# Carrying softmax shares with the sorted rows, and summing expert results into the residual by accumulating gathers

### Which function is being tuned?

```python
# B=16, S=256, D=256 -> 4096 tokens; E=64 experts, F=64 hidden, K=4 per token
def ffn(x):                                   # used twice, around attention
    logits = flat @ router_w
    scores = softmax(logits)
    _, topk_idx = top_k(logits + router_bias, K)
    topk = take_along_axis(scores, topk_idx)
    topk = topk / topk.sum(-1, keepdims=True) # shares of the 4 chosen experts
    comb = zeros((n, E)).at[arange(n)[:, None], topk_idx].set(topk)
    g = silu(einsum('nd,edf->nef', flat, wg))
    u = einsum('nd,edf->nef', flat, wu)
    routed = einsum('ne,nef,efd->nd', comb, g * u, wd)
    sg = silu(einsum('nd,sdh->nsh', flat, swg))
    su = einsum('nd,sdh->nsh', flat, swu)
    return routed + einsum('nsh,shd->nd', sg * su, swd)

x = x + 0.5 * ffn(layernorm(x))
x = x + attention(layernorm(x))               # 16 heads, 8 kv heads, causal
x = x + 0.5 * ffn(layernorm(x))
```

### What was edited?

In the first layer the rows carry four softmax shares where they carried four result positions. The shares are now computed group by group in routing (a tanh form of the exponential in place of `Exp`), before the group's rows are scattered. In `experts`, VectorE picks a row's share out of the row's four, and the gate product is multiplied by it. Attention's gathers add the rows straight to `x_res` by the DMA's own addition; the VectorE additions and the `yk` buffers go. The four gathers of one tile add to the same place, so each waits for the one before it to land, and GpSimd issues them in four portions over a stage. All blocks are opened with `no_gpsimd_drain=True`. The second layer keeps its own way.

```diff
 # route_and_shared
-        block = m.stack.enter_context(nc.Block())
+        block = m.stack.enter_context(nc.Block(no_gpsimd_drain=True))   # in all four functions
...
+                if first_layer:
+                    pool.wait_ge(shared_out, g + 1)
                 pool.wait_ge(rows_ready, g + 1)
...
+            def shift_group(g):
+                its = chosen[:, :, g * GT:(g + 1) * GT]
+                link(nc.vector.tensor_reduce(best[:, 0:GT], its.rearrange("p k t -> p t k"), AX.X, ALU.max))
+                nc.vector.tensor_tensor(its, its, best[:, 0:GT].unsqueeze(1).broadcast_to([P, K, GT]),
+                                        ALU.subtract).then_inc(routed, 1)
+            def share_group(g):
+                th, tot_g = ex[:, :, g * GT:(g + 1) * GT], tot[:, 0:GT]
+                v.wait_ge(ex_done, g + 1)
+                link(nc.vector.tensor_scalar(under, th, -1.0, 1.0, ALU.mult, ALU.add))
+                link(nc.vector.reciprocal(under, under))
+                link(nc.vector.scalar_tensor_tensor(th, th, 1.0, under, ALU.add, ALU.mult))
+                link(nc.vector.tensor_reduce(tot_g, th.rearrange("p k t -> p t k"), AX.X, ALU.add))
+                link(nc.vector.tensor_scalar(tot_g, tot_g, 2.0, None, ALU.mult))
+                link(nc.vector.reciprocal(tot_g, tot_g))
+                nc.vector.tensor_tensor(xn[:, g * GT:(g + 1) * GT, D + K:XW].rearrange("p t k -> p k t"), th,
+                                        tot_g.unsqueeze(1).broadcast_to([P, K, GT]), ALU.mult).then_inc(shared_out, 1)
...
-                nc.vector.tensor_copy(xn[:, :, D + K:XW], st.result_rows[:, :, :])
...
                     gate(g, 1)
                     take_logits(g)
+                    shift_group(g)
...
                     gate(g, 2)
+                    share_group(g)
                     take_rows(g)
...
-            shift_logits()
+            if late:
+                shift_logits()
-            shares()
+            if late:
+                shares()
...
+            def tangents(g):
+                act.wait_ge(routed, g + 1)
+                its = slice(g * GT, (g + 1) * GT)
+                nc.scalar.activation(ex[:, :, its], chosen[:, :, its], ACT.Tanh, scale=0.5).then_inc(ex_done, 1)
...
                 silu(g, 1)
+                if first_layer:
+                    tangents(g)
...
-            exponentials()
+            if late:
+                exponentials()
 # experts
             def take_x(s):
                 if s >= 4:
                     pool.wait_ge(xT_done, s - 4 + 3)
+                    pool.wait_ge(share_link, 3 * (s - 4) + 2)
...
+                if real(p) and not scatters:
+                    v.wait_ge(silu_done, p + 3)
+                    v.wait_ge(share_link, 3 * p + 3)
+                    for j in range(2):
+                        last = nc.vector.scalar_tensor_tensor(h[b][:, j, :], sg[b][:, j, :], share[q][:, j:j + 1],
+                                                              p_u[b][:, j * P + F:(j + 1) * P], ALU.mult, ALU.mult)
+                    last.then_inc(h_done, 1)
...
+            def shares(s, q):
+                if real(s) and not scatters:
+                    b = q % 2
+                    v.wait_ge(x_in[q], (s - q) * 4 + 16)
+                    nc.vector.tensor_tensor(ours[b][:, :, :], xt[q][:, :, D:D + K],
+                                            st.tag[:, ds(2 * s, 2)].unsqueeze(2).broadcast_to([P, 2, K]),
+                                            ALU.is_equal).then_inc(share_link, 1)
+                    v.wait_ge(share_link, 3 * s + 1)
+                    nc.vector.tensor_tensor(ours[b][:, :, :], ours[b][:, :, :], xt[q][:, :, D + K:XW], ALU.mult).then_inc(share_link, 1)
+                    v.wait_ge(share_link, 3 * s + 2)
+                    nc.vector.tensor_reduce(share[q][:, :], ours[b][:, :, :], AX.X, ALU.add).then_inc(share_link, 1)
...
-                gate(s - 1, 1)
+                gate(s - 1, 1, (q + 3) % 4)
+                shares(s, q)
...
 # attention
-            def take(b, par, ks):
+            def take(b, par, k):
                 if there(b):
...
+                    for j in range(TB):
+                        t = TB * b + j
+                        wait(pool, got[TB * par + j], (b // 2 * K + k) * 16)
+                        pool.indirect_dma_start(X[:, t * D:(t + 1) * D], None, io.results[0:NX * P, :],
+                                                bass.IndirectOffsetOnAxis(ap=st.rows[:, k, t:t + 1], axis=0),
+                                                compute_op=ALU.add).then_inc(got[TB * par + j], 16)
             def stage(s, par):
-                take(s + 3, 1 - par, (0, 1, 2))
+                take(s + 3, 1 - par, 0)
                 add_turned(s + 1, 0)
                 first_rest(s + 1, 0)
+                take(s + 3, 1 - par, 1)
                 add_turned(s + 1, 1)
-                take(s + 3, 1 - par, (3,))
                 third_parts(s + 1, 0)
                 first_rest(s + 1, 1)
+                take(s + 3, 1 - par, 2)
                 third_parts(s + 1, 1)
                 root(s + 2)
                 place_v(s + 1, 1 - par)
+                take(s + 3, 1 - par, 3)
...
-            def combine(b, par, ks):
...
-                            nc.vector.scalar_tensor_tensor(X[:, ds(t * D, D)], yk[TB * par + j][:, k, :], st.comb_t(t, k),
-                                                           X[:, ds(t * D, D)], ALU.mult, ALU.add).then_inc(combined, 1)
-            def summed(b):
+            def summed(b, par):
                 if there(b):
-                    v.wait_ge(combined, K * TB * (b + 1))
+                    for j in range(TB):
+                        v.wait_ge(got[TB * par + j], (b - par) * 8 * K + 16 * K)
```

More of the change, by code:

```diff
@@ L132, in route_and_shared @@
         best = spare_dn.take(NT)
+        under = spare_dn.take(K * GT).rearrange("p (k t) -> p k t", t=GT)
         tot = spare_dn.take(NT)
@@ L173, in route_and_shared @@
             rstd_ready = m.sem(n + "rstd_ready")
+            shared_out = m.sem(n + "shared_out")
         experts_in = m.sem(n + "experts_in")
@@ L671, in experts @@
         y_ready = m.sem(n + "y_ready")
-        if scatters:
-            ours = [m.sb(n + f"ours{i}", [P, 2, K]) for i in range(2)]
+        ours = [m.sb(n + f"ours{i}", [P, 2, K]) for i in range(2)]
+        if not scatters:
+            share = [m.sb(n + f"share{i}", [P, 2]) for i in range(4)]
+            share_link = m.sem(n + "share_link")
+        else:
             offs = [m.sb(n + f"offs{i}", [P, 2, K]) for i in range(2)]
@@ L678, in experts @@
             dest_ready = m.sem(n + "dest_ready")
-        block = m.stack.enter_context(nc.Block())
+        block = m.stack.enter_context(nc.Block(no_gpsimd_drain=True))
         src = io.sorted_x.rearrange("(i p j) d -> p i j d", j=2, p=P)
@@ L897, in _, with gate @@
             v.sem_inc(hT_copied, 2)
-            def gate(p, b):
-                if real(p):
+            def gate(p, b, q):
+                if real(p) and not scatters:
[5 more added lines that the diff above has]
+                    last.then_inc(h_done, 1)
+                elif real(p):
                     v.wait_ge(silu_done, p + 3)
@@ L928, in two @@
                 keep_hidden(s - 2, (q + 2) % 4)
-                gate(s - 1, 1)
+                gate(s - 1, 1, (q + 3) % 4)
+                shares(s, q)
                 destinations(s, q)
                 keep_hidden(s - 1, (q + 3) % 4)
-                gate(s, 0)
+                gate(s, 0, q)
+                shares(s + 1, q + 1)
                 destinations(s + 1, q + 1)
@@ L1109, in attention @@
         weights_in = m.sem(n + "weights_in")
-        yk = [m.sb(n + f"yk{i}", [P, K, D]) for i in range(R)]
         stats = m.sb(n + "stats", [P, TB, 6])
@@ L1153, in attention @@
         got = [m.sem(n + f"got{i}") for i in range(R)]
-        combined = m.sem(n + "combined")
         stats_done = m.sem(n + "stats_done")
@@ L1323, in _ @@
                 stage(s, s % 2)
+            pool.wait_ge(out_rstd_ready, B)
         @block.vector
@@ L1371, in add_out @@
                     nc.vector.tensor_tensor(x2, p_q[:, :], x2, ALU.add).then_inc(x_added, 1)
-            def combine(b, par, ks):
+            def summed(b, par):
                 if there(b):
[L1376 to L1382, removed]
-                            nc.vector.scalar_tensor_tensor(X[:, ds(t * D, D)], yk[TB * par + j][:, k, :], st.comb_t(t, k),
-                                                           X[:, ds(t * D, D)], ALU.mult, ALU.add).then_inc(combined, 1)
-            def summed(b):
-                if there(b):
-                    v.wait_ge(combined, K * TB * (b + 1))
+                    for j in range(TB):
+                        v.wait_ge(got[TB * par + j], (b - par) * 8 * K + 16 * K)
             def row_stats(b):
@@ L1442, in stage @@
                     if k == 9:
-                        summed(s + 2)
+                        summed(s + 2, par)
```

(9 more changed lines are left out.)

### What did one profiled run look like?

How to read it: one execution, slowest core, us unless ns; L and a number is a source line. 1 busy time by engine, 2 the same in 40 slices (tenths; PEclk the granted TensorE clock), 3 DMA queues, 4 the chain that set the end, 5 groups by cost and what they waited for, 6 DMA issues and landing times. The chain is left out here.

```text
span 1491.8 us, 27796 instructions
## 1 busy us (share of the span) xinstructions
PE 1258.0 (84%) x7970; PEld 814.2 (55%) x7971; DVE 906.6 (61%) x2890; ACT 711.2 (48%) x1370; POOL 857.2 (57%) x1056
## 2 busy tenths in 40 slices
PE   5999993999997168989999899679999399988866
PEld 3565652777775044545555454346565277666643
DVE  5778762222221479999999997268686343356536
ACT  1111111666564058988898898311111065555540
POOL 1575655444443776777777732046666467777760
PEclk9999996999999569999999999779999699999988
DMA  9993324899896311111111100122223378899974
GB/s 369 394 398 112 119 81 143 256 298 299 279 299 223 100 43 44 37 49 35 49 35 49 35 0 1 70 102 105 93 107 121 129 243 274 261 327 360 353 270 155
DMA packets 111701, 250.54 MB, mean 168 GB/s; under 512 B 23184, under 2 KB 56592, under 8 KB 110224
## 3 DMA queue, kind: packets, MB, share of 16 engines
q0 software_dynamic: 43008, 127.71, 24.9%
q1 hardware_dynamic: 61136, 106.47, 21.2%
q10 hardware_dynamic: 7488, 15.57, 3.1%
HBM read 134.58 MB, written 115.08 MB: 167 GB/s over the span
## 5 line engine op out<-in xcount | busy, mean ns | idle before, releaser
L253 POOL DMA_INDIRECT sorted_x<-r_xn,rows x256 | 258.0, 1008 | 190.5 <-DVE rows L353 103.6
L761 POOL DMA_INDIRECT results<-e_y,e_dest x192 | 186.9, 973 | 81.7 <-issue 43.9
L796 PE MATMUL e_p_u<-up,e_xT 128*128 x1536 | 210.4, 281 | 6.8 <-ACT e_hT L852 5.5
L796 PEld LDWEIGHTS e_p_u<-up,e_xT 128*128 128x128 f32 x1536 | 191.1, 196 | 12.9 <-issue 12.4
L1339 DVE TENSOR_REDUCE a_mx<-a_p_s 128x2 f32<-128x512 f32 x256 | 172.3, 682 | 14.7 <-PE a_p_s L1594 13.0
L788 PE MATMUL e_p_x<-ident,e_xt 128*128 128x128 f32 x768 | 128.6, 292 | 62.0 <-DMA e_xt<-sorted_x 60.8
L859 ACT ACTIVATE e_y<-e_p_y 128x512 f32<-128x512 f32 x192 | 114.6, 597 | 119.6 <-PE e_p_y L811 60.6
L492 ACT ACTIVATE r_hT<-r_p_g 128x512 f32<-128x512 f32 x60 | 35.8, 597 | 277.4 <-PE r_p_u L524 277.4
L1493 ACT ACTIVATE a_prob<-a_p_e 128x512 f32<-128x512 f32 x256 | 148.9, 606 | 10.2 <-PE a_p_e L1605 8.5
L788 PEld LDWEIGHTS e_p_x<-ident,e_xt 128*128 128x128 f32 x768 | 83.4, 144 | 126.4 <-DMA e_xt<-sorted_x 76.2
L841 ACT ACTIVATE e_xT<-e_p_x 128x512 f32<-128x512 f32 x192 | 114.4, 596 | 74.8 <-PE e_p_x L788 65.7
(11 more groups left out here) (209 smaller groups left out, 2280.5 us busy)
## 6 DMA issues: line engine op xcount, KB each, us to landing
sorted_x<-r_scratch SPq DMA_DIRECT2D x48, 528.0 KB, 16.4
e_xt<-sorted_x POOLq DMA_DIRECT2D x96, 264.0 KB, 4.3
e_xt<-sorted_x SPq DMA_DIRECT2D x96, 264.0 KB
e_dn<-in_dn SPq DMA_DIRECT2D x384, 64.0 KB, 3.3
results<-e_y POOLq DMA_DIRECT2D x96, 256.0 KB, 3.7
yk<-results ACTq DMA_DIRECT2D x24, 512.0 KB
up<-in_up SPq DMA_DIRECT2D x2, 4096.0 KB, 21.1
up<-in_up SPq DMA_DIRECT2D x8, 1024.0 KB, 5.3
```

The costliest lines, as they stand in the source:

```text
L253: pool.indirect_dma_start(io.sorted_x[:, :], bass.IndirectOffsetOnAxis(ap=st.rows[:, k, t:t + 1], axis=0), xn[:, t, :], None).then_inc(sca ...
L761: pool.indirect_dma_start(io.results[:, :], bass.IndirectOffsetOnAxis(ap=dest[:, i:i + 1], axis=0), y[p % 4][:, j, :], None).then_inc(y_ou ...
L796: last = nc.tensor.matmul(p_u[b][:, j * P:(j + 1) * P], xT[b][:, j, c, :], st.up[:, ds(at[j] + c * 2 * F, 2 * F)], start=(c == 0), stop=(c ...
```

### What were the times without the change?

| | us |
|---|---|
| median of 3 runs | 1493.31 (1487.03 to 1495.82) |
| the profiled execution's own time | 1493.66 |
| its span in the profile | 1491.8 |
| TensorE busy in the span | 1258.0 (84%) |
| VectorE busy | 906.6 (61%) |
| ScalarE busy | 711.2 (48%) |
| GpSimd busy | 857.2 (57%) |

### What did the forecast say?

Attention was taken as bound by VectorE, then by TensorE once the additions go. 1493.3 - 22 (stages) + 5 (start) + 4 (routing) + 1 (experts) - 6 (drains, table load) = 1475, shaded to 1477 us, between 1460 and 1497.

### Did it help?

Slower: a run takes 0.87% more time than it did.

| | before | after |
|---|---|---|
| median of 6 runs, us | 1492.82 (1487.03 to 1495.82) | 1505.09 (1502.44 to 1508.88) |
| span of the profiled execution, us | 1491.8 | 1506.9 |
| attention, GpSimd's first operation to its last, us | 474.0 | 496.6 |

The ratio of after to before is 1.0087, 95% interval 1.0060 to 1.0114: about 13 us slower. Four lines of the page of the kernel after, in the same 40 slices (37.7 us each here): in attention VectorE fell from 9 to 7, and TensorE fell with it, from 9 to 8, while GpSimd rose from 7 to 8.

A forecast was written before the change was run, and what follows sets the result against it.

The forecast's parts named there:

- The strongest way to slower: Attention: accumulating gathers land much later, GpSimd waits every stage, 1.5 us more per stage, about 1520 us; slower 0.14.
- The start of attention, 5 us: First two lookahead stages of attention: landing waits make gather pairs slower with nothing to fill the gap, 5 us added.
- the forecast had 3.1: Attention's start: a pair of gathers takes about 3.1 us with a wait for each landing, where it took 2.5.
- VectorE is the tightest, 1.4 us less in each of 16 stages.: Attention: removing VectorE's additions makes TensorE the limit and saves 1.4 us in each of 16 stages, 22 us in all.
- the forecast's 74: Attention: VectorE's busy time falls from 94.26 to some 74 us in 100 without the additions.
- The forecast's 23.6 us: Attention: a stage of about 25 us shrinks to 23.6, kept above TensorE's 22.7 by waits on ScalarE and GpSimd.
- Routing and experts, 5 us: Routing: seven small operations per group, mostly under TensorE's work, add 4 us; experts: the share's operations hide, adding 1 us.
- The drains, 5 us: Ends of all blocks: leaving out the drains, which lie in gaps such as that before attention, takes off 5 us.
- the table load of the exponential: The exponential's table load: 1 us taken off.
- -17: Attention's two terms together: 22 us off for its stages and 5 us added at its start.

### Why was the prediction wrong?

The forecast was 1477 us, 16 us faster, with 1460 to 1497 as the range; the kernel took 1505.09, 0.87% slower than before.

**The main cause.** In attention the change traded 5.1 us of VectorE work a stage for 4.6 us of GpSimd work (eight gathers at 1569 ns instead of 998), and GpSimd became the tightest engine: occupied for 51.3 of the 54.2 us of two stages, where it had been for 42.3 of 50.9. TensorE's waits for GpSimd's results rose from 5.6 to 16.0 us in 300. The step of the forecast that failed is a silent one: it took off VectorE's work, let an accumulating gather hold GpSimd no longer than a plain one, and expected TensorE to be the limit. It priced only waits for landing, with the time that a plain gather takes to land. With only the addition left out of the gathers, everything else as changed, the kernel took 1479.79 us instead of 1505.09. With plain gathers and the additions back on VectorE it took 1480.29 (0.9915 of before), so attention's part costs 26 us against that; by the traces attention took 22.6 us more than before the change.

**The strongest way to slower, as it was put.** The forecast named a late landing, with GpSimd standing at its new waits in every stage. The landing did grow, from 2.8 to 3.8 us, but the waits cost nothing in a steady stage: with the same accumulating gathers, in the same order but each into a place of its own and without such a wait, attention took 497.1 us (the clearing of those places taken off) against 496.6, and the kernel 1508.53. GpSimd was working, not waiting.

**The start of attention, 5 us.** The first normalisation factors came 29.4 us after attention's start instead of 21.2, 8 us later. Only the first gathers wait for a landing, about 3 us more in all than the 0.30 us that stands ahead of any gather; most of the rest is again the longer time of each gather on GpSimd. A pair of gathers that had to wait began some 4 us after the pair before it, where the forecast had 3.1:

```profile
492.92 1.54 POOL L1362 DMA_INDIRECT x_res<-results,rows  x1 [1.94 <-DMA x_res<-results,rows]
494.76 1.54 POOL L1362 DMA_INDIRECT x_res<-results,rows  x1 [0.30 <-issue]
497.07 1.54 POOL L1362 DMA_INDIRECT x_res<-results,rows  x1 [0.77 <-DMA x_res<-results,rows]
```

**"VectorE is the tightest, 1.4 us less in each of 16 stages."** VectorE was the busiest (94.26 of 100 us) and fell to 75.18, near the forecast's 74, but the gain was too large even with gathers that cost GpSimd nothing more. With neither additions nor accumulation two stages took 49.7 us instead of 50.9: 0.6 us a stage. The forecast's 23.6 us was right for the short stage (23.8) and took no notice that every second one is longer (25.9, hardly below the 26.0 of before). So the whole gain could be some 10 us, not 22. What holds the longer stage at 25.9 us was not tested.

**Routing and experts, 5 us.** This was right in kind. Experts lasted 0.6 us longer though VectorE's work there rose from 38 to 93 us in 180. In the traces of the six kernels that compute the softmax shares in routing, experts begin at 258.1 to 261.6 us; in the kernel before without GpSimd's drains at the ends of blocks they begin at 253.0. So routing cost 5 to 9 us in these executions, where 4 was forecast. As a difference of two ratios (0.9915 with the shares and without the drains, 0.9860 as before but without the drains) the shares cost 8 us, but the two intervals overlap a little, and the first kernel's attention was 5 us shorter (468.5 for 473.5 us) by its cheaper additions, so the cost outside attention may be larger.

**The drains, 5 us.** This term, which no row pinned down, was too small by a factor of four: without GpSimd's drain at the end of each block, and with no other change than one wait at attention's end, the kernel was 21 us faster (interval 15 to 27). The traces before and after the change place 7.1 us in the gap between experts and attention (9.68 to 2.57), 6.9 us at the second layer's last block (1462.36 less 1453.53, against 1476.54 less 1474.63), 1.9 us between attention and the second layer (2.27 to 0.40), and 1.3 us at the start of experts (3.68 to 2.36), 17.2 us in all; the rest was not placed.

In ratios the outcome is then -21 (drains) + 8 (shares) + 26 (attention) = +13 us; the three are differences of successive runs, so they add up by construction. The forecast had -5, +4 (routing and experts less the table load of the exponential) and -17. That the kernel came out only 13 us slower was luck: a loss that the forecast had not seen was partly covered by a gain four times as large as it had assumed.

### What carries over to other kernels?

Before work moves off the tightest engine, put a price on what takes its place, and count the engine that issues a transfer as an engine that works: here GpSimd's row stood at 73% and its issue gaps made that 83%, so that 0.57 us more for each gather was enough to make it the limit. Ask also how close the next engine is, over a whole repeating unit of the pipeline and not over its shortest stage. Parts of a change that are independent should be timed one by one; here leaving out the drains was worth 21 us and was buried under losses of 34 us.

### What did the runs show of the hardware?

- An accumulating gather of 128 rows of 1 KB keeps GpSimd for 1.56 to 1.57 us, a plain one for 0.97 to 1.00, and lands 3.8 instead of 2.8 us after its issue, in every run that had them. "Perfetto Trace Analysis" of the Trainium skill says, in "Summary: the profiler window per engine type", that such a record ends when the descriptors are written and leaves the movement of data out; 1.57 us against a landing at 3.8 agrees.
- The order in which GpSimd issues matters as much as the cost: the same accumulating gathers took 1535.54 us with six in a row and 1508.53 us in portions of two. The fastest run of all issued six plain gathers in a row (1472.22 us); plain gathers in portions without landing waits were not tried.
- The drain at a block's end cost about 7 us behind experts in both layers, where GpSimd had just issued many DMAs (gaps of 9.68 and 8.83 us became 2.56 and 1.92 without it), and 1 to 2 us behind routing and attention (3.68 to 2.34 and 2.27 to 0.40).
- GpSimd's records overlap: an operation right behind a gather is shown as beginning 0.6 us before the record of an accumulating gather ends, and as longer by as much. The rotation's sum below is shown with 1.60 us; with plain gathers it took 1005 ns in the mean, and it would end where it does here if it began with the end of the gather. Its mean of 1.4 us after the change therefore need not be a slowdown.

```profile
713.90 1.57 POOL L1362 DMA_INDIRECT x_res<-results,rows  x1 [0.30 <-issue]
714.90 1.60 POOL L1293 TENSOR_TENSOR a_qk<-a_turn_c,a_turn_s 128x384 f32<-128x384 f32 x1
```
